# Writing a routed expert stage's output straight from its rows, with four tiles' expert numbers loaded at once

## The chip, the cores and the metric

One core of one Trainium2 chip runs the whole program. The metric is the device time of one execution in microseconds (us); the number to compare is the median over runs. PE is the tensor engine, DVE the vector engine, ACT the scalar engine, POOL the GpSimd engine, and SP the engine that issues nearly all plain DMAs.

## The reference, cut to what matters

`x` is 32 sequences of 256 tokens with 128 features. Two blocks follow each other, each behind a layer norm whose scale and shift come from a conditioning vector: a gated linear attention, and a block with latent attention and four experts.

```python
x = x + ga * attention_1(layernorm(x) * (1 + ca) + sa)
h = layernorm(x) * (1 + cb) + sb
# the second block, on h:
r = h + mla_attention(rmsnorm(h, norm1_w), ...)
a = rmsnorm(r, norm2_w)
top = argmax(a @ gate_w.T + gate_b)                  # one expert of four per token
y = relu(a @ W1[top].T + b1[top]) @ W2[top].T + b2[top]
out = x + gb * (r + y)                               # gb: 128 numbers per sequence
```

So the last step needs, for each token, the expert's result `y`, the sum `r`, the gate `gb` of its sequence and the first block's result `x`.

## The kernel before, in words

The kernel stands in stages that follow each other on every engine.

1. **First block** (to about 408 us). It leaves `x` in `x_res` in the core's own memory (SBUF), 64 tiles of 128 tokens.
2. **Batch stage** (about 408 to 1104 us). One turn of a software pipeline per sequence (`BATCH_TURNS`); the steps of eight sequences at different depths (`NORM` ... `ROUTE`) are interleaved by hand in eight slots `j`. `TAIL` adds the attention result (`r`, kept in `r_res`), norms it into `a2` and picks the expert. `ROUTE` is the scatter: POOL writes the 128 rows of a tile (128 features and the token's number, 129 floats) with an indirect DMA into `rows_dram`, each at its place in its expert's region; two such DMAs a turn (L1113). Every engine runs its instructions in the order written; semaphores order the engines. SP issues all other DMAs: `mod_bc`, the parts of queries and keys to `parts_dram` and back (`qs`, `ks`), and the row maxima to `negmax_dram` and back to `qs`.
3. **Expert stage** (about 1104 to 1284 us). After a short plan on DVE there are 68 tiles of up to 128 rows, each of one expert (`SORTED_TILES`; `TILE_TURNS`: turns 4 to 63 run in a hardware loop, four tiles to a round of it, the others are written out). A table in SBUF tells each tile's first row and expert. Turn `i` works at several depths: SP loads the rows of tile `i+3` (`LOAD`) after DVE has taken the token numbers of tile `i-1` (`to_ready`); PE transposes tile `i+1`, computes the second layer of tile `i-2` (`OUTPUT`) and then the first of tile `i` (`HIDDEN`). DVE copies the expert's weights and biases to fixed places, since only DVE reads at a computed address here: w1 and b1 for tile `i+1` (L1483, L1484), the numbers `to` (L1490), w2 and b2 for tile `i-1` (L1495, L1496). Each of the two pairs has its own load of the expert's number from the table into a register. ACT copies the result out of the accumulator (PSUM) to `ys` (L1245), and POOL scatters it to `y_dram` by token number (L1129). `to` of tile `n` waits until the scatter of tile `n-4` has landed (`y_out`).
4. **Output stage** (about 1284 us to the end). Sixteen turns of four tiles: SP loads `y` from `y_dram` and the gates from `rowmod_dram`, DVE makes `(y + r) * gb + x` in three steps (L1508, L1511, L1516), and SP stores to `out`.

The functions `place_biases`, `part_store`, `body`, `tile_body` and `out_body` are defined once per engine.

## Time and profile before

| | |
|---|---|
| median of three runs | 1330.22 us |
| lowest and highest | 1327.92 and 1331.62 us |
| the profiled execution's own time | 1331.87 us |
| its span in the profile, first to last instruction | 1330.1 us |
| mean granted clock of PE | 0.938 |
| busy share of the span: PE, DVE, ACT, POOL | 81%, 73%, 48%, 49% |

The span leaves out some 1.8 us of the execution around the first and last instruction. A busy share is a mean over four stages with different limits, so the stages are to be read apart. "PEld" is PE's weight load, which overlaps PE; a name with q (SPq) is an engine's instruction queue: DMA issues, register work and waits.

### The profile page before, as it was taken

What the parts mean: (1) busy time and instruction counts of PE and PEld (TensorE: products, weight loads), DVE (VectorE), ACT (ScalarE), POOL (GpSimd) and SP (SyncE); (2) the same over time, 40 slices, a digit from 0 to 9 for tenths busy, and PEclk for the clock granted to TensorE, in tenths of its full rate; (3) what the DMA queues carried; (4) which work ended last, traced back from release to release, by engine and by line L of the source; (5) the groups of instructions that cost most, each with busy time, mean ns of one, the idle gap of its engine ahead of it and who ended that gap; (6) DMA issues with size and microseconds to landing.
All of it is one profiled execution on the core that took longest, in us unless ns stands there. A gap on an engine that the chain in (4) does not pass through costs nothing.

```text
span 1330.1 us, 33978 instructions
## 1 busy us (share of the span) xinstructions
PE 1071.1 (81%) x9664; PEld 765.5 (58%) x9664; DVE 969.3 (73%) x2464; ACT 643.7 (48%) x1553; POOL 656.1 (49%) x1056
## 2 busy tenths in 40 slices
PE   3869999999952788888888888888888864999940
PEld 1446566565641465656565565656566544999940
DVE  2759999999844777877877878878788623555547
ACT  2334645546411366656556566566566541444420
POOL 0542322322225476777677677777776553444420
PEclk9879999999985799999999999999999986999985
DMA  7100000000002643433434434434344201121138
GB/s 218 42 4 6 8 8 4 8 5 7 9 4 57 124 101 81 104 93 91 101 85 102 95 90 100 97 84 101 91 93 100 49 15 37 55 59 55 55 109 231
DMA packets 112773, 92.47 MB, mean 70 GB/s; under 512 B 12739, under 2 KB 104547, under 8 KB 109318
## 3 DMA queue, kind: packets, MB, share of 16 engines
q1 hardware_dynamic: 108358, 82.75, 26.1%
q0 software_dynamic: 4352, 8.96, 2.0%
q8 instruction: 30, 0.49, 0.2%
q14 instruction: 33, 0.27, 0.1%
HBM read 51.44 MB, written 39.44 MB: 68 GB/s over the span
## 4 chain that ended last, share of the span: by engine, by line
PE 18%; issue 14%; POOL 12%; DMA 9%; DVE 7%; ACT 7%; SPq 1%; POOLq 1%; ACTq 1%; DVEq 0%
PE PS L1753 5%; PE PS L1740 5%; ACT pexp L1146 4%; DMA qs<-negmax_dram 4%; POOL rt L1066 3%; POOL rows_dram L1113 2%; POOL pexp L1044 2%; DMA o_sb<-y_dram 1%; DVE nm L1286 1%; PE PS L1750 1%; PE PS L1542 1%; ACT parts L1158 1%; DMA parts_dram<-parts 1%; DMA negmax_dram<-nT 1%; DVE parts L1357 1%
## 5 line engine op out<-in xcount | busy, mean ns | idle before, releaser
L1286 DVE TENSOR_REDUCE nm<-PS 128x2 f32<-128x512 f32 (+1 forms) x384 | 255.4, 683 | 77.2 <-PE PS L1582 44.3
L1146 ACT ACTIVATE pexp<-PS 128x512 f32<-128x512 f32 x384 | 214.1, 593 | 115.7 <-PE PS L1542 71.7
L1044 POOL TENSOR_SCALAR_AFFINE_SELECT pexp<-pexp 128x512 f32<-128x512 f32 x256 | 163.3, 638 | 113.9 <-ACT pexp L1146 112.6
L1129 POOL DMA_INDIRECT y_dram<-rt,to x68 | 66.1, 972 | 104.7 <-ACT rt L1245 79.4
L1565 PE MATMUL PS<-pexp,v 128*32 128x256 f32 (+1 forms) x2048 | 110.4, 333 | 1.3 <-ACT o_sb L1152 0.9
L1590 PE MATMUL PS<-ks,qs 128*128 128x256 bf16 x512 | 99.1, 276 | 0.0
L1542 PE MATMUL PS<-qs,ks 128*128 128x256 bf16 x512 | 83.3, 278 | 12.5 <-DMA qs<-negmax_dram 11.5
L1585 PE MATMUL PS<-above_sb,ident_b 128*128 128x256 bf16 x256 | 71.6, 280 | 23.7 <-DVE nm L1286 20.7
L1565 PEld LDWEIGHTS PS<-pexp,v 128*32 128x32 f32 x2048 | 53.8, 109 | 45.3 <-issue 19.2
L569 PE MATMUL PS<-qg_bd,kg 128*128 128x512 f32 x128 | 63.3, 618 | 17.5 <-DVE sg L434 17.0
L1753 PE MATMUL PS<-pexp 128*128 128x128 f32 x544 | 76.9, 285 | 0.0
L1113 POOL DMA_INDIRECT rows_dram<-a,row_at x64 | 64.8, 1013 | 23.2 <-issue 20.0
L1740 PE MATMUL PS<-o_sb,pexp 128*128 128x128 f32 x544 | 75.2, 281 | 0.0
L222 POOL TENSOR_SCALAR ln_ve<-ln_mv 128x4 f32<-128x4 f32 x16 | 3.7, 229 | 143.6 <-DVE ln_mv L370 143.6
L1158 ACT ACTIVATE parts<-rt 128x256 bf16<-128x256 f32 x64 | 26.7, 417 | 96.8 <-POOL rt L1066 96.7
L1250 ACT ACTIVATE pexp<-PS 128x512 f32<-128x512 f32 x68 | 40.6, 597 | 59.8 <-PE PS L1753 47.3
L1483 DVE COPY pexp<-w 128x512 f32 x68 | 32.9, 483 | 49.7 <-PE PS L1753 33.0
L238 POOL TENSOR_TENSOR x_res<-x_res,yg 128x512 f32 (+1 forms) x16 | 20.3, 1270 | 98.3 <-DVE yg L406 98.3
L1753 PEld LDWEIGHTS PS<-pexp 128*128 128x128 f32 x544 | 67.5, 195 | 0.0
L1740 PEld LDWEIGHTS PS<-o_sb,pexp 128*128 128x128 f32 x544 | 66.1, 192 | 0.4
L1542 PEld LDWEIGHTS PS<-qs,ks 128*128 128x128 bf16 x512 | 40.4, 98 | 43.8 <-issue 20.0
L320 ACT ACTIVATE sq<-PS 128x1024 f32<-128x1024 f32 x16 | 16.4, 1026 | 100.3 <-PE PS L599 100.3
(235 smaller groups left out, 2910.2 us busy)
## 6 DMA issues: line engine op xcount, KB each, us to landing
parts_dram<-parts SPq DMA_DIRECT2D x64, 192.0 KB, 2.1
qs<-parts_dram SPq DMA_DIRECT2D x32, 384.0 KB
ks<-parts_dram SPq DMA_DIRECT2D x32, 384.0 KB
parts_dram<-parts SPq DMA_DIRECT2D x64, 128.0 KB, 1.8
pexp<-rows_dram SPq DMA_DIRECT2D x68, 64.5 KB, 1.8
mod_bc<-rowmod_dram SPq DMA_DIRECT2D x32, 128.0 KB
parts_dram<-parts SPq DMA_DIRECT2D x64, 64.0 KB, 1.5
o_sb<-y_dram SPq DMA_DIRECT2D x16, 256.0 KB, 4.0
```

The source lines that it names most:

```text
L569: pe.matmul(PS[:, AB[j], :], kg[:, j * P:(j + 1) * P], qg_bd[:, j, :, :].rearrange("p h t -> p (h t)"), start=True, stop=True).then_inc(S[ ...
L1044: pool.affine_select(out=buf, in_=buf, compare_op=ALU.is_ge, fill=0.0, base=0, pattern=[[0, 4], [1, P]], channel_multiplier=-1).then_inc(S ...
L1113: pool.indirect_dma_start(rows_dram[:, :], bass.IndirectOffsetOnAxis(row_at[:, t:t + 1], 0), a2[s.par][:, t, :], None).then_inc(rows_out, 16)
L1129: pool.indirect_dma_start(y_dram[:, :], bass.IndirectOffsetOnAxis(to[n.c % 4][:, 0:1], 0), ys[n.c % 4][:, :], None).then_inc(y_out[n.c % 4 ...
L1146: act.activation(pexp[:, hg % 2, x * 512:(x + 1) * 512], PS[:, PB[g % 2], :], ACT.Exp, scale=float(MD) ** -0.5).then_inc(S["prob_ready"], 1)
L1286: dve.tensor_reduce(to, PS[:, XB[g % 2], :].rearrange("p (h k) -> p h k", h=heads), AX.X, ALU.max, negate=True)\
L1542: mm = pe.matmul(bank[:, c * T:(c + 1) * T], k[:, 4 * hg + 2 * x + c, 0:P], q[:, 4 * hg + 2 * x + c, :], start=True, stop=True)
L1565: mm = pe.matmul(PS[32 * c:32 * c + 32, OB, o], v1[s.par][:, kt, rd, e, c, :], pexp[:, hg % 2, pr], start=(kt == 0 and e == 0), stop=(kt = ...
L1585: pe.matmul(bank.rearrange("p (h k) -> p h k", h=2)[:, :, P:2 * P], ident_b[:, :], above[:, :].unsqueeze(1).broadcast_to([P, 2, P]), start ...
L1590: mm = pe.matmul(bank[:, c * T:(c + 1) * T], q[:, h, P:2 * P], k[:, h, :], start=False, stop=True, skip_group_check=True)
L1740: mm = pe.matmul(bank, hidT[n.par][:, m, :], w2_now[n.par][:, m, :], start=False, stop=(m == HT - 1))
L1753: mm = pe.matmul(PS[:, HB[n.par], m * P:(m + 1) * P], w1_now[n.par][:, m * P:(m + 1) * P], xsT[n.par][:, :], start=False, stop=True, skip_ ...
```

## The change

- A row in `rows_dram` grows from 129 to 513 floats (`ROW`): besides the 128 normed features and the token's number it holds `r` (`RES`), the gate `gb` (`GB`) and `x` (`XR`). DVE writes `r` into the row buffer `a2` instead of `r_res`; in each batch turn SP adds two DMAs, which fill the other two parts of `a2`, and the scatter waits for them and for `r`.
- In the expert stage SP issues a second DMA per tile, `REST`: 128 rows of 384 floats (`r`, gate, `x`). It has a load of the tile's first row from the table of its own.
- DVE, in place of ACT, takes the result out of PSUM: `y + r` (`prod`), then `* gb` (`gated`). POOL adds `x` and scatters to `out` itself, with a bounds check that drops the filler rows. `y_dram` and the whole output stage are gone.
- The experts' numbers of four tiles are loaded by one instruction per loop round. b1 and b2 lie side by side and are copied together (640 columns), and w2 in the same turn as w1, to four buffers. The buffers of the expert stage lie in the memory of `qs` and `ks` (so the order below shows the table and the new tiles as `qs`).
- Small ones: the filler rows have 513 floats as well; in the batch stage POOL scales `xn` in place, and ACT's two squares write their unused output to `a1` and `a2`.

```diff
+ROW = 4 * D + 1
+RES, GB, XR = D + 1, 2 * D + 1, 3 * D + 1
...
-        rows_dram = nc.dram_tensor("rows_dram", (NE * REGION + NE * P, D + 1), F32, kind="Internal").ap()
-        y_dram = nc.dram_tensor("y_dram", (B * T + 2 * NE * P, D), F32, kind="Internal").ap()
+        rows_dram = nc.dram_tensor("rows_dram", (NE * REGION + NE * P, ROW), F32, kind="Internal").ap()
+        out_rows = out.rearrange("b t d -> (b t) d")
...
@@ SP, batch turn, after the loads of qs and ks
+                if on_(LATE):
+                    s = i + LATE
+                    if not isinstance(s.n, int) or s.n > 2:
+                        sp.wait_ge(rows_out, 16 * TB * (s.n + -2))
+                    sp.dma_start(a2[s.par][:, :, GB:XR], rowmod_dram[bass.ds(s.n, 1), 3:4, :].broadcast_to([P, TB, D]))\
+                      .then_inc(gb_in[s.par], 16)
+                    sp.dma_start(a2[s.par][:, :, XR:ROW], x_res[:, bass.ts(s.n, TB), :]).then_inc(gb_in[s.par], 16)
...
@@ SP, tile turn
-                    sp.dma_start(xs[n.c % 4][:, :], rows_dram[bass.ds(at_row, P), :]).then_inc(tile_in[n.c % 4], 16)
+                    sp.dma_start(xs[n.c % 4][:, :], rows_dram[bass.ds(at_row, P), 0:D + 1]).then_inc(tile_in[n.c % 4], 16)
+                if on_(REST):
+                    n = i + REST
+                    rest_row = row(table[0:1, 0, bass.ds(n.n, 1)], mybir.EngineType.SP, NE * REGION + (NE - 1) * P)
+                    wait(sp, "ys_ready", n + -4)
+                    sp.dma_start(rest[n.c % 4], rows_dram[bass.ds(rest_row, P), RES:ROW]).then_inc(rest_in[n.c % 4], 16)
...
@@ POOL, batch turn: the scatter
                         wait(pool, "number_ready", s)
+                        wait(pool, "r_ready", s)
+                        pool.wait_ge(gb_in[s.par], 32 * (s.uses + 1))
...
@@ POOL, tile turn
+                    wait(pool, "gated_ready", n)
...
+                    pool.tensor_tensor(ys[n.c % 4], gated[n.c % 4], rest[n.c % 4][:, 2 * D:3 * D], ALU.add)\
+                        .then_inc(S["ys_ready"], 1)
                     wait(pool, "to_ready", n)
                     wait(pool, "ys_ready", n)
-                    pool.indirect_dma_start(y_dram[:, :], bass.IndirectOffsetOnAxis(to[n.c % 4][:, 0:1], 0),
-                                            ys[n.c % 4][:, :], None).then_inc(y_out[n.c % 4], 16)
+                    pool.indirect_dma_start(out_rows, bass.IndirectOffsetOnAxis(to[n.c % 4][:, 0:1], 0), ys[n.c % 4], None,
+                                            bounds_check=B * T - 1, oob_is_err=False).then_inc(y_out[n.c % 4], 16)
...
@@ DVE, tile turn
+                        if i.c % 4 == 0:
+                            experts["turn"] = four_rows(table[0:1, 1, bass.ds(n.n, 4)], mybir.EngineType.DVE, NE - 1)
+                        e_hid = experts["turn"][i.c % 4]
...
+                if on_(BACK):
+                    n = i + BACK
+                    wait(dve, "y_mm", n)
+                    dve.wait_ge(rest_in[n.c % 4], 16 * (n.k + n.c // 4 + 1))
+                    dve.tensor_tensor(prod[n.c % 4], PS[:, YB[n.par], 0:D], rest[n.c % 4][:, 0:D], ALU.add)\
+                       .then_inc(S["prod_ready"], 1)
...
+                    dve.tensor_tensor(gated[n.c % 4], prod[n.c % 4], rest[n.c % 4][:, D:2 * D], ALU.mult)\
+                       .then_inc(S["gated_ready"], 1)
...
@@ ACT, tile turn
-                    act.activation(ys[n.c % 4][:, :], PS[:, YB[n.par], 0:D], ACT.Copy).then_inc(S["ys_ready"], 1)
...
@@ the output stage, on SP and on DVE, is removed
```

On SP, in the expert stage's loop, one tile's instructions before (`pexp<-rows_dram` is the load of the tile's rows; ISA and REGISTER_ALU are register work; TENSOR_LOAD reads the table):

```order
L921 ISA
L921 TENSOR_LOAD table
L921 ISA x2
L996 ISA
L996 DMA pexp<-rows_dram 128x129
L898 REGISTER_ALU
```

The same place in the changed kernel (`qs<-rows_dram` is the new load of sum, gate and first result):

```order
L918 ISA
L918 TENSOR_LOAD qs
L918 ISA x2
L1004 ISA
L1004 DMA pexp<-rows_dram 128x129
L918 ISA
L918 TENSOR_LOAD qs
L918 ISA x2
L896 REGISTER_ALU
L1009 ISA
L1009 DMA qs<-rows_dram 128x384
L896 REGISTER_ALU
```

The whole sequence of register work, table load and DMA stands twice per tile now.

On DVE, in the same loop, from the copy of b1 to that of b2, before:

```order
L1484 COPY parts<-bias 96x512
L1487 ISA
L1489 ISA
L1490 CAST to<-pexp 128x1
L921 ISA
L921 TENSOR_LOAD table
L921 ISA x2
L898 REGISTER_ALU
L1495 ISA
L1495 COPY o_sb<-w2e 128x512
L1496 ISA
L1496 COPY parts<-bias 96x128
```

A whole tile in the changed kernel (`ks<-bias` both biases, `ks<-w2e` the second layer's weights, then the numbers, the add out of PSUM and the product):

```order
L896 REGISTER_ALU
L1490 ISA
L1490 COPY pexp<-w 128x512
L1492 ISA
L1492 COPY ks<-bias 96x640
L1493 ISA
L1493 COPY ks<-w2e 128x512
L1499 CAST qs<-pexp 128x1
L1504 TENSOR_TENSOR qs<-PS,qs 128x128
L1509 TENSOR_TENSOR qs<-qs 128x128
```

The table load has left the tile (one stands at the head of each loop round), a copy is gone, and an add and a product stand behind the cast.

## Rows read from the trace of the kernel before

**Rows 1.** The page: busy tenths in 40 slices, 33 us each

```profile
PE   3869999999952788888888888888888864999940
DMA  7100000000002643433434434434344201121138
```

**Rows 2.** Windows: length, busy us (instructions) of PE, PEld, DVE, ACT, POOL; clock; DMA share; GB/s

```profile
1140.00:1260.00 120.00, 119.05 (x1127) 114.73 (x1126) 68.42 (x256) 53.38 (x155) 50.02 (x52) 1.00 0.19 56
1285.00:1330.10 45.10, 0.00 (x0) 0.00 (x0) 32.76 (x48) 0.00 (x0) 0.00 (x0) 0.51 0.81 233
```

**Rows 3.** Groups, 1140 to 1260 us: busy us, mean ns, idle before

```profile
L1129 POOL DMA_INDIRECT y_dram<-rt,to x52 | 50.8, 977 | 71.3 <-ACT rt L1245 52.3 <-issue 18.2 <-DVE to L1490 0.9
...
L1483 DVE COPY pexp<-w 128x512 f32 x52 | 25.6, 492 | 35.4 <-PE PS L1753 23.6 <-issue 11.9
L1495 DVE COPY o_sb<-w2e 128x512 f32 x51 | 21.8, 427 | 16.2 <-PE PS L1740 10.1 <-issue 4.8
...
L1484 DVE COPY parts<-bias 96x512 bf16 x51 | 17.3, 339 | 0.0
...
L1245 ACT ACTIVATE rt<-PS 128x128 f32<-128x128 f32 x51 | 14.2, 278 | 23.1 <-PE PS L1740 23.1
...
L1496 DVE COPY parts<-bias 96x128 bf16 x51 | 9.4, 184 | 0.0
L1490 DVE CAST to<-pexp 128x1 uint32<-128x1 f32 x51 | 6.9, 135 | 0.5 <-DMA y_dram<-rt,to 0.5
```

**Rows 4.** Waits of SP's queue, 1140 to 1260 us: total, times, longest

```profile
SPq L898 <- DVE to L1490: 51.8, 51, 1.8
```

**Rows 5.** Timeline, end of the expert stage: start, length

```profile
1273.05 0.27 PE L1730 MATMUL PS<-ident_sb,pexp 128*128 128x128 f32 x1
...
1279.37 0.28 ACT L1245 ACTIVATE rt<-PS 128x128 f32<-128x128 f32 x1 [0.41 <-PE PS L1740]
1280.37 0.28 ACT L1245 ACTIVATE rt<-PS 128x128 f32<-128x128 f32 x1 [0.73 <-PE PS L1740]
1280.44 0.96 POOL L1129 DMA_INDIRECT y_dram<-rt,to  x1 [1.22 <-ACT rt L1245]
1281.70 0.96 POOL L1129 DMA_INDIRECT y_dram<-rt,to  x1 [0.30 <-issue]
1284.03 0.40 SPq L1007 DMA_DIRECT2D o_sb<-y_dram  x1
```

**Rows 6.** Groups by shape, 490 to 1060 us: busy us, mean ns

```profile
L1113 POOL DMA_INDIRECT rows_dram<-a,row_at x54 | 54.7, 1013 | 17.7 <-issue 17.7
...
L1085 POOL TENSOR_TENSOR r_res<-xc,mod_bc 128x256 f32 x21 | 15.4, 732 | 3.9 <-POOL xc L1082 3.7 <-ACT pexp L1146 0.2
...
L1297 DVE TENSOR_TENSOR on<-PS,rec 128x256 f32<-128x256 f32 x28 | 11.9, 424 | 1.0
...
L1055 POOL TENSOR_TENSOR nr<-nm,nparts 128x32 f32<-128x32 f32 x28 | 6.9, 245 | 2.2
...
L1337 DVE TENSOR_TENSOR place<-PS,nextrow 128x8 f32<-128x8 f32 x28 | 4.3, 155 | 0.0
```

**Rows 7.** Two lines of SP: ns min/median/max, first and last start

```profile
L996 SPq DMA_DIRECT2D pexp<-rows_dram x4: 332/341/374, 1114.4 to 1117.8; - x4
...
L951 SPq DMA_DIRECT2D mod_bc<-rowmod_dram x32: 367/373/1497, 406.9 to 990.0; - x32
```

**Rows 8.** The scatter L1129, all 68: issue to landing

```profile
DMA to landing us min/median/max: 2.2/2.3/3.7
```

**Rows 9.** The page, DMA issues: count, KB each, us to landing

```profile
pexp<-rows_dram SPq DMA_DIRECT2D x68, 64.5 KB, 1.8
```

**Rows 10.** Timeline of POOL at the start of the batch stage

```profile
411.05 0.72 POOL L1082 TENSOR_TENSOR xc<-xn,mod_bc 128x256 f32<-128x256 f32 x1 [4.05 <-DMA mod_bc<-rowmod_dram]
```

**Rows 11.** DMA view, 1103 to 1114 us, 40 slices of 0.275 us

```profile
GB/s 0 0 0 0 0 0 0 0 0 0 0 240 0 0 0 60 180 0 0 0 225 15 0 0 0 240 0 0 0 165 75 0 0 0 240 0 0 0 0 0
```

**Rows 12.** The page: the chain that ended last, shares by line

```profile
PE PS L1753 5%; PE PS L1740 5%; ACT pexp L1146 4%; DMA qs<-negmax_dram 4%; POOL rt L1066 3%; POOL rows_dram L1113 2%; POOL pexp L1044 2%; DMA o_sb<-y_dram 1%; DVE nm L1286 1%; PE PS L1750 1%; PE PS L1542 1%; ACT parts L1158 1%; DMA parts_dram<-parts 1%; DMA negmax_dram<-nT 1%; DVE parts L1357 1%
```

More of the change, by code:

```diff
@@ L688, in feed_forward_constants @@
     ones = sb("ones_sb", [P, P], BF16)
-    filler = sb("filler", [P, D + 2 * NE])
+    filler = sb("filler", [P, ROW - 1 + 2 * NE])
     token = sb("token", [P, B * TB])
@@ L802, in feed_forward @@
         onT = sb("onT", [P, T])
-        sqk = sb("sqk", [P, TB, D])
         s2 = sb("s2", [P, TB])
@@ L806, in feed_forward @@
         s2r = sb("s2r", [P, TB])
-        a2 = [sb(f"a2_{n}", [P, TB, D + 1]) for n in range(3)]
+        a2 = [sb(f"a2_{n}", [P, TB, ROW]) for n in range(3)]
         a2T = sb("a2T", [D, T])
@@ L859, in feed_forward @@
         mod_in = sem("mod_in")
-        gb_in = [sem("gb_in0"), sem("gb_in1")]
+        gb_in = [sem(f"gb_in{n}") for n in range(3)]
+        rest_in = [sem(f"rest_in{n}") for n in range(4)]
         rows_out = sem("rows_out")
@@ L915, in feed_forward, with four_rows @@
         PLANNED = 15
-        LOAD, ROWS, HIDDEN, SECOND, OUTPUT, BACK = 3, 1, 0, -1, -2, -2
-        GATHER = 2
+        LOAD, ROWS, HIDDEN, REST, OUTPUT, BACK = 3, 1, 0, 0, -2, -2
         def row(cell, engine, most):
             return nc.values_load(cell, engines=(engine,), min_val=0, max_val=most)
+        def four_rows(cells, engine, most):
+            return nc.values_load_multi_w_load_instructions(cells, engines=(engine,), min_val=0, max_val=most)[1]
         @block.sync
@@ L1125, in tile_body @@
                     n = i + BACK
+                    wait(pool, "gated_ready", n)
+                    if not isinstance(n.n, int) or n.n >= 4:
+                        pool.wait_ge(y_out[n.c % 4], 16 * (n.k + n.c // 4))
+                    apart(pool)
+                    pool.tensor_tensor(ys[n.c % 4], gated[n.c % 4], rest[n.c % 4][:, 2 * D:3 * D], ALU.add)\
+                        .then_inc(S["ys_ready"], 1)
                     wait(pool, "to_ready", n)
@@ L1480, in tile_body @@
                     n = i + ROWS
-                    e_hid = row(table[0:1, 1, bass.ds(n.n, 1)], mybir.EngineType.DVE, NE - 1)
+                    if isinstance(i.n, int):
+                        e_hid = row(table[0:1, 1, bass.ds(n.n, 1)], mybir.EngineType.DVE, NE - 1)
+                    else:
+                        if i.c % 4 == 0:
+                            experts["turn"] = four_rows(table[0:1, 1, bass.ds(n.n, 4)], mybir.EngineType.DVE, NE - 1)
+                        e_hid = experts["turn"][i.c % 4]
                     wait(dve, "hidT_mm", n + -2)
                     dve.tensor_copy(w1_now[n.par][:, :], w1[:, bass.ds(e_hid * HID, HID)]).then_inc(S["hidden_set"], 1)
-                    dve.tensor_copy(b1_now[n.par][:, :], bias3[:, bass.ds(e_hid * HID, HID)]).then_inc(S["hidden_set"], 1)
+                    wait(dve, "y_mm", n + -4)
+                    dve.tensor_copy(b_now[n.c % 4], bias3[:, bass.ds(e_hid * (HID + D), HID + D)]).then_inc(S["hidden_set"], 1)
+                    dve.tensor_copy(w2_now[n.c % 4], w2[:, bass.ds(e_hid * HT, HT), :]).then_inc(S["output_set"], 1)
                 if on_(HIDDEN):
```

128 lines of the change are left out of this document (43 added, 85 removed).

## The prediction

> **What bounds the kernel now.** I read the page first, for the stages. In its slices of 33 us [rows 1] PE is at 8 or 9 through the first block and the batch stage, falls to 6 and 4 in the 33rd and 34th (the pipeline drains, the tiles are planned), is at 9 through the expert stage and at 0 in the last slice and a half, where the DMA engines are busiest. The windows say the same in numbers [rows 2]: in the expert stage PE works 119.05 of 120 us at the full clock of 2.4 GHz, so there PE is the bound; in the last 45.1 us PE, ACT and POOL do nothing, DVE works 32.76 us and the DMA engines 81% of the time at 233 GB/s. That is the output stage, and nothing else runs beside it: it is pure length.
>
> Next, the groups in those 120 us [rows 3]. The counts lie between 51 and 52, so a tile takes 120 / 51.5 = 2.33 us. Of them DVE is busy 1.33, ACT 1.04, POOL 0.97 (their busy times [rows 2] by 51.5). The waits of SP's queue [rows 4]: it stood 51.8 us in 51 waits for DVE's `to`, 1.02 us per tile. So SP, which has one load per tile to issue, spends 2.33 - 1.02 = 1.31 us on it, nearly all in register work and the table load. This is the number to remember: a queue that is never counted as busy is more than half full.
>
> **What goes.** The output stage: `1284.03` is SP's first instruction in it and the span ends at 1330.1, 46.1 us [rows 5, 2]. ACT's copy, 0.28 us per tile [rows 3], goes too, but ACT had slack.
>
> **What the tile loop costs after.** Engine by engine.
>
> PE: the same matmuls, 2.33 us.
>
> DVE: w1 0.49, w2 0.43, `to` 0.135 [rows 3]. The joint bias copy: 512 columns take 339 ns and 128 take 184, so 0.40 ns a column, and 640 take 0.39. Add and product of 128 columns: 8 columns take 155 ns (out of PSUM), 256 take 424 [rows 6], so 128 take about 0.285 each; with 0.04 between them 0.61. Sum 2.06 us. What the register loads cost beside it is not shown alone; DVE's idle time put to "issue" before its two copies is 16.7 us in 120 [rows 3], 0.32 per tile with two loads per tile, so with one per four tiles between 0 and 0.32. DVE: 2.06 to 2.38.
>
> POOL: the add of 128 columns between 245 ns (32 columns) and 732 (256) [rows 6], 0.45 by their slope, and the scatter 0.98: 1.4 us. The bounds check is in no row; nothing below, and up to 0.9 us above would be hidden.
>
> SP: the load of before stays, 1.31. The second transfer has its own register work and table load. Lower bound: the first four loads, written out and unwaited, started 3.4 us apart over three steps, 1.13 each [rows 7]. Upper bound: 1.31, the looped one with the branch of the round in it. In the loop it has the register steps that the written-out ones lack, and longer rows issue in 373 ns instead of 332 [rows 7]; I take 1.27. SP: 1.31 + 1.27 = 2.58, call it **2.6 us per tile** (2.44 to 2.7). That is above PE's 2.33, so SP becomes the bound of the expert stage.
>
> A second limit lies close. DVE does `to` of tile n and then the add of tile n-2; `to` waits for the scatter of n-4. So from `to` to add, product, POOL's add, scatter, landing and `to` again two tiles pass. The loop: 0.135 + 0.285 + 0.04 + 0.285, POOL's add 0.45, launch of the scatter 0.79 (ACT's copy ended at 1279.65, the scatter began at 1280.44 [rows 5]), landing 2.3 [rows 8], hand-offs 0.3 in all (estimate: the last scatter, 1281.70, landed by 1284.0 and SP started at 1284.03 [rows 5]). Sum 4.6, or 2.3 per tile; with a landing 0.6 later it is 2.6 too.
>
> **The stage in time.** SP starts loading at 1114.4 [rows 7]. Turns up to 3 hold seven loads and four second transfers, written out: 11 x 1.13 = 12.4, to 1126.8. Sixty looped turns: 156, to 1282.8. The last load starts 0.8 later and lands 1.8 later [rows 9], 1285.4. PE then has, as before, the last tile's transpose to its last accumulator, 1273.05 to 1280.37 [rows 5], 7.3 us: 1292.7. Then add, product, POOL's add, launch and landing, 0.285 + 0.04 + 0.285 + 0.45 + 0.79 + 2.3 + 0.2 = 4.35: **1297.1**, where 1330.1 stood. That is -33.0: 46.1 gained, 13 given back, of which most is 60 x (2.6 - 2.33) = 16 less the slack that SP's early loads have.
>
> **What the stages ahead pay.** (a) The four filler writes ahead of the first `mod_bc` grow from 66 KB to 263 KB each. POOL waited 4.05 us for that `mod_bc` with nothing else running [rows 10], so the added 0.79 MB shows in full. At the output stage's 233 GB/s [rows 2] it is 3.4 us, at the 240 GB/s peak 3.3, at a rate above both less: I take +2.4, 0 to 3.4. (b) The last two row scatters and the pad scatters are four times as long; a 66 KB one shows as one slice of 240 GB/s [rows 11], so 263 KB take about 1.1 us instead of 0.3, +0.8 to its landing. It delays the start of the expert stage once, +0.7, and in the two or three drained turns at the end of the batch stage, where DVE waits for the landing, about +1.2 in all.
>
> The Trainium skill (DMA: Bandwidth & Descriptors, Anatomy of one DMA) fits such a DMA as 2.0 us plus its bytes at 436 GB/s. By it the landing would be 2.6 us instead of 2.15, +0.45 and not +0.8, and (b) would be about 1 us smaller; no row here has a scatter of that size, so both stay open.
>
> (c) The batch turns. POOL's scatter lies on the chain that ended last: L1113 has 2% of it, some 27 us, or 27 scatters of 1.01 us [rows 12, 6]. Two more waits and their register work stand ahead of the pair; I take 0.1 us in each of 28 turns, +3 (0 to 6). The scatter's own time on POOL: 1013 ns for rows of 516 bytes, 977 for 512 [rows 6, 3], both of 128 rows; it seems to go by rows, so +0 (the other end is a rival below). Traffic: 128 KB of gates, 128 KB of `x` and 393 KB more in the two scatters. SP issues the two new DMAs after the loads of `qs` and `ks` and ahead of the next parts, where it waits anyway. The transfer back of the row maxima is 4% of the chain [rows 12], and the scatter's data mostly land before it; +1 (0 to 6). DVE's sum goes to another place at the same cost.
>
> Sum: -33.0 + 2.4 + 0.7 + 1.2 + 3 + 1 = -24.7. The profiled execution took 1331.87, 1.8 over its span, and lies 1.65 over the median, so the sum stands against the span's 1330.1, which is as good as the median of 1330.22: **1305.5 us**.
>
> **Rivals.**
> - *PE stays the bound.* SP's second transfer comes cheaper than 1.02 us, or its table load overlaps. For: SP's 1.31 has never been seen twice in a row. Against: 1.13 unwaited. The loop then takes PE's 2.33, 16 us less minus the slack, and the end is near **1293**.
> - *The landing loop decides.* The second load moves 197 KB per tile on the same engines as the scatter. If landings go from 2.3 to 3.3 (3.7 was the longest [rows 8]), the loop takes 5.6 / 2 = 2.8 per tile, 60 x 0.2 = +12: **1317**. The Trainium skill (same page, Queues, rings and completion order) has each DMA engine switch between queues only after a whole packet; by it a scatter's part can wait behind a packet of the load, which is this mechanism.
> - *The batch stage pays more.* The DMA engines are at 3 to 4 tenths there [rows 1] and get 40% more bytes; if the maxima come 0.3 us later and POOL's scatter takes 0.2 us longer, it is 28 x 0.3 + 56 x 0.2 = +20: **1325**.
> - *Slower: POOL's scatter goes by bytes.* If a row of 2052 bytes costs four of 516, a scatter takes 4 us instead of 1; with POOL on the chain in each turn that is 64 x 3 = +192: **1498**. It decides from 25 / 64 = 0.4 us per scatter on. For it: no row has long rows; against: 512 and 516 bytes cost by rows.
>
> **How the numbers follow.** SP-bound as summed 0.50, PE-bound 0.12, landing loop 0.15, batch stage pays more 0.13, scatter by bytes 0.07, nothing moves 0.03. The range 1290 to 1325 leaves out the last two and the tails. A measurement of this kernel can tell 0.3%, 4 us. Faster by more 0.89, within 0.03, slower by more 0.08.
>
> **What would show it.** Right: no DMA into `out` from SP; SP's waits for `to` near nothing in the tile loop and its DMA issues 2.6 us apart in pairs; PE idle about a tenth there, ended by the load of rows; the turns of the batch stage longer by 0.1 to 0.2 us. Wrong: PE still at 119 of 120 us; DVE's `to` waiting for scatters; a scatter of rows over 1.4 us on POOL.

## The result: slower by 1.6%

The changed kernel takes **1352.41 us** (median of four runs, 1348.56 to 1354.38) against 1330.34 us for the kernel before beside it: ratio 1.016, 95% interval 1.0143 to 1.0177. The forecast was 1305.5, faster; the sign is wrong and the time lies outside the range. One kernel of the experiments (loads ahead, add on DVE, late fill) needs a word on states: two of its ten executions ran at a granted clock of 0.73 and 0.64 and took 1423 and 1572 us; its ratio leaves them out, and its median is 1332.35 with them and 1331.8 without.

The slices of the page after, against [rows 1]: the empty tail of PE is gone, but PE now stands at 8 where it had 9, and the DMA engines are busier from the 15th slice on, but for the last.

```profile
PE   3869999999943798888888888888888754888885
DMA  7100000000004554654655554655655313333432
```

A window of the expert stage after, in the columns of [rows 2]:

```profile
1140.00:1260.00 120.00, 104.98 (x893) 99.75 (x893) 63.97 (x241) 30.62 (x80) 69.63 (x79) 0.93 0.40 108
```

PE works 105 of 120 us instead of 119, with 893 instructions instead of 1127, and the granted clock is 0.93 instead of 1.00. By its busy time no engine there is full.

When the row scatters (L1111), the first row loads (L1004) and the last scatters (L1133) stood, from three lines of the kernel after (ns min/median/max, first and last start in us):

```profile
L1111 POOL DMA_INDIRECT rows_dram<-a,row_at x64: 956/972/1219, 528.7 to 1115.5; - x64
...
L1004 SPq DMA_DIRECT2D pexp<-rows_dram x68: 332/333/367, 1130.6 to 1325.0; - x68
...
L1133 POOL DMA_INDIRECT out<-qs x68: 989/992/1292, 1142.4 to 1343.0; - x68
```

and the row scatter of the kernel before, for the same purpose; its first load and last scatter are in [rows 7] and [rows 5]:

```profile
L1113 POOL DMA_INDIRECT rows_dram<-a,row_at x64: 954/971/1212, 525.1 to 1105.8; - x64
```

From these the span divides into three pieces. "Forecast" is the same piece worked out of the prediction's own terms.

| piece, us | before | forecast | after |
|---|---|---|---|
| to the first row load | 1114.4 | 1122.7 | 1130.6 |
| first row load to last scatter (the stage) | 167.3 | 180.2 | 212.4 |
| last scatter to the end | 48.4 | 2.5 | 7.2 |
| span | 1330.1 | 1305.4 | 1350.2 |

So of 44.8 us between forecast and result 32.2 lie in the expert stage, 7.9 ahead of it, 4.7 behind it. The stage goes at (1343.0 - 1142.4) / 67 = 2.99 us a tile; the forecast had 2.6 and the kernel before 2.35.

Who waits there, from the waits of the kernel after, 1150 to 1340 us (total us, times, longest):

```profile
DVE qs L1499 <- DMA out<-qs: 44.6, 37, 2.6
...
DVE pexp L1490 <- issue: 36.5, 16, 2.6
...
PE PS L1746 <- DVE ks L1492: 21.1, 14, 2.0
```

The first is the copy of the row numbers (`to`) waiting for an earlier scatter's landing. The second is DVE standing 2.3 us, once in a round of four tiles, with nothing to wait for: the four-number load. The third is PE, waiting at just those places for the bias copy that comes behind. The timeline of the same kernel across one such place (start, length, idle before; weight loads and most other lines left out):

```profile
1203.33 0.29 DVE L1509 TENSOR_TENSOR qs<-qs 128x128 f32<-128x128 f32 x1
...
1204.25 1.11 PE L1736 MATMUL PS<-ks,pexp 128*128 128x128 f32 x8
...
1206.16 0.43 DVE L1490 COPY pexp<-w 128x512 f32 x1 [2.53 <-issue]
...
1206.96 0.38 PE L1746 MATMUL PS<-one,ks 96*128 96x128 bf16 x4 [1.60 <-DVE ks L1492]
...
1207.18 1.85 PE L1749 MATMUL PS<-pexp 128*128 128x128 f32 x8
```

DVE's last work ends at 1203.62 and its next begins at 1206.16; PE runs dry for 1.60 us behind it. And the eight matmuls after it take 1.85 us instead of 1.11: from 1207.0 to 1210.6 the granted clock is 0.55, about the lower of the two levels (1.2 GHz), right after PE's idle time. The lower clock is not what sets the pace: from 1150 to 1260 us it is 0.92 here and 1.00 in the kernel with sum and gate first (below), which keeps the four-number load and goes at nearly the same pace, 2.97 us a tile. What DVE's queue did, from the line of the four-number load in the kernel after, and from the line of single loads in the kernel before:

```profile
L922 DVEq FUSED_REGOPS  x60: 183/186/190, 1144.2 to 1314.8; - x60
...
L922 DVEq TENSOR_LOAD <-qs x15: 960/966/1061, 1143.1 to 1312.9; - x15
```

```profile
L921 DVEq TENSOR_LOAD <-table x136: 297/304/562, 1108.6 to 1276.4; - x136
```

One number takes 0.30 us, four take 0.97, and the register work of four numbers follows in one piece, 4 x 0.19 and gaps (one every 0.27 us or so). Little is saved per number, and all of it stands in one place. The Trainium skill (Runtime: NRT & Kernel Launch, Instruction fetch mechanics) puts register loads from HBM at some 200 ns per register even in bulk; this table lies in SBUF, and the trace agrees all the same: (0.97 - 0.30) / 3 = 0.22.

### The profile page after: what moved, and what is told of

Its sections match the earlier page's. It is cut to its first block and busy times, and to the rows that moved or that the text cites. A ratio compares the mean times of both kernels' runs of the same rounds, so it can differ in the third digit from the quotient of the medians.

```text
span 1350.2 us, 34295 instructions
## 1 busy us (share of the span) xinstructions
PE 1085.4 (80%) x9664; PEld 777.5 (58%) x9664; DVE 956.0 (71%) x2484; ACT 623.9 (46%) x1485; POOL 708.9 (53%) x1124
## 5 line engine op out<-in xcount | busy, mean ns | idle before, releaser
L1133 POOL DMA_INDIRECT out<-qs x68 | 71.6, 1054 | 60.4 <-issue 41.4
L1581 PE MATMUL PS<-above_sb,ident_b 128*128 128x256 bf16 x256 | 71.5, 279 | 24.8 <-DVE nm L1285 22.2
L1749 PE MATMUL PS<-pexp 128*128 128x128 f32 x544 | 82.5, 299 | 0.0
L1736 PE MATMUL PS<-ks,pexp 128*128 128x128 f32 x544 | 80.2, 294 | 0.0
L1111 POOL DMA_INDIRECT rows_dram<-a,row_at x64 | 64.9, 1014 | 28.5 <-issue 23.0
L1749 PEld LDWEIGHTS PS<-pexp 128*128 128x128 f32 x544 | 72.5, 207 | 0.0
L1736 PEld LDWEIGHTS PS<-ks,pexp 128*128 128x128 f32 x544 | 71.1, 204 | 1.0
L1128 POOL TENSOR_TENSOR qs<-qs 128x128 f32<-128x128 f32 x68 | 45.8, 674 | 44.3 <-DVE qs L1509 43.0
L1538 PEld LDWEIGHTS PS<-qs,ks 128*128 128x128 bf16 x512 | 40.2, 98 | 44.8 <-issue 20.1
L555 PE MATMUL PS<-wvg,hT 128*128 128x512 f32 x128 | 62.7, 635 | 1.2 <-DVE og L475 0.9
```

What stands on the lines that cost most here:

```text
L1111: pool.indirect_dma_start(rows_dram[:, :], bass.IndirectOffsetOnAxis(row_at[:, t:t + 1], 0), a2[s.par][:, t, :], None).then_inc(rows_out, 16)
L1133: pool.indirect_dma_start(out_rows, bass.IndirectOffsetOnAxis(to[n.c % 4][:, 0:1], 0), ys[n.c % 4], None, bounds_check=B * T - 1, oob_is_e ...
L1538: mm = pe.matmul(bank[:, c * T:(c + 1) * T], k[:, 4 * hg + 2 * x + c, 0:P], q[:, 4 * hg + 2 * x + c, :], start=True, stop=True)
L1581: pe.matmul(bank.rearrange("p (h k) -> p h k", h=2)[:, :, P:2 * P], ident_b[:, :], above[:, :].unsqueeze(1).broadcast_to([P, 2, P]), start ...
L1736: mm = pe.matmul(bank, hidT[n.par][:, m, :], w2_now[n.c % 4][:, m, :], start=False, stop=(m == HT - 1))
L1749: mm = pe.matmul(PS[:, HB[n.par], m * P:(m + 1) * P], w1_now[n.par][:, m * P:(m + 1) * P], xsT[n.par][:, :], start=False, stop=True, skip_ ...
```

## The experiments

The expectations call DVE VectorE, PE TensorE, ACT ScalarE, POOL GpSimd and SP SyncE. The sixteen runs are four groups of four, each on one chip with the kernel before beside it. Where no other kernel is named, an edit is made to the changed kernel. "Stage" is first row load to last scatter, read from each profile. The unaltered changed kernel was profiled for the result above and in the second and fourth group, with a stage of 212.4, 213.1 and 212.0; in the first and third group it was not run.

### One edit at a time

**Single loads, that of the next tile behind this tile's copies** (the first of a round of four stands ahead of its own).

```diff
-                            experts["turn"] = four_rows(table[0:1, 1, bass.ds(n.n, 4)], ...)
-                        e_hid = experts["turn"][i.c % 4]
+                            experts[0] = row(table[0:1, 1, bass.ds(n.n, 1)], ...)
+                        e_hid = experts[i.c % 4]
...
                     dve.tensor_copy(w2_now[n.c % 4], ...)
+                    if not isinstance(i.n, int) and i.c % 4 < 3:
+                        experts[i.c % 4 + 1] = row(table[0:1, 1, bass.ds((n + 1).n, 1)], ...)
```

> Only the number loads of VectorE change: instead of one load of four tiles' expert numbers at the head of each round of four tiles, each tile's number is loaded alone, and that of the next tile right behind this tile's copies. Theory (the round of four tiles takes 12.1 us because VectorE stands for about 2.4 us at the four-number load while nothing is left for it to do, and this stands in series with the loop row's number copy, sum, product, add, scatter, landing): the stall goes to about 0.5 us a round, the round to about 10.2, 64 tiles save some 30 us, and the kernel takes about 1322. Rival (the loop over the landing sets the pace alone, and VectorE's stall lies in its slack): the gaps move, the round stays at 12, 1350. Rival (SyncE's two row loads are the bound): 1350 also.

**Single loads ahead of the tile's own copies** (`e_hid = row(...)` in each turn, as before).

> Undoes one part: VectorE loads each tile's expert number by itself ahead of that tile's copies, as the kernel before did, instead of four at the head of a round. Theory (a load of four numbers costs 2.4 us of standing still once in four tiles; a single one costs about 0.35 to 0.5 each): nearly the same sum per round, 1.4 to 2.0 against 2.4, but spread, so that each falls into the copy's landing wait at least in part: 1335 to 1345. Rival (four numbers at once save time as meant: 4 x 0.5 against one load): slower, 1360.

**Sum and gate ahead of the row-number copy:** on DVE the block `if on_(BACK)` is written before the block `if on_(HIDDEN)`.

> Only VectorE's order changes: sum and gate of tile n-2 stand ahead of the row-number copy of tile n, not behind it, so that the copy's wait for the scatter of tile n-4 does not hold up the sum of tile n-2. Theory (the loop over the landing holds two tiles, 4.8 us, with VectorE's 2.4 us stall in it once in four tiles): the loop then spans more than two tiles, the landing is hidden, what is left is VectorE's own work and stall, about 2.65 a tile, so 1352 - 68*0.4 = 1325 to 1332. Rival (the stall alone, the landing waits only fill slack): 1348 to 1352. Rival (TensorE waits for the weight copies, which then come later): slower than 1355.

**The second row load on ACT's queue.**

```diff
@@ SP, tile turn
-                if on_(REST):
-                    ...
-                    sp.dma_start(rest[n.c % 4], ...)
@@ ACT, tile turn, last
+                if on_(REST):
+                    rest_row = row(table[...], mybir.EngineType.Activation, ...)
+                    wait(act, "ys_ready", n + -4)
+                    act.dma_start(rest[n.c % 4], ...)
@@ ACT, ahead of the first tile turn
+            act.wait_ge(plan, PLANNED)
...
```

> Only the queue of the second row load changes: the number of the tile's first row and the load of its last three parts are issued from ScalarE, behind its Relu, instead of SyncE. Theory of the forecast (SyncE's two loads of 1.3 us each are the bound of a tile, 2.6): the tile falls toward VectorE's 2.3, 1352 toward 1330. Rival (VectorE's stall and the loop over the landing set 3.0 a tile): no change within 5 us, since SyncE waits anyway; or a few us slower, as ScalarE's work comes later behind its own register load.

| edit | time, us | against before (95%) | stage | a tile |
|---|---|---|---|---|
| none (the result above, not of this group) | 1352.41 | 1.0143 to 1.0177 | 212.4 | 2.99 |
| single loads, behind the copies | 1346.88 | 1.0083 to 1.0117 | 198.9 | 2.80 |
| single loads, ahead of the copies | 1339.44 | 1.0026 to 1.0060 | 190.2 | 2.67 |
| sum and gate first | 1358.47 | 1.0177 to 1.0211 | 210.2 | 2.97 |
| second load on ACT | 1368.51 | 1.0244 to 1.0278 | 219.7 | 3.10 |

In this group the first row load stood at 1139 to 1141 us instead of 1130.6, though the code ahead of it is that of the changed kernel; so the stages are compared, not the totals. Some 5 of these 9 us are there at the last row scatter (1120.7 to 1122.4 us, against 1115.5), the rest lies in the landing behind it. Both ways of single loads help, by 13 and 22 us, less than the 30 expected of the first. The order on DVE alone does next to nothing (2 us where 20 to 27 were expected), and SP relieved alone costs 7 us: beside the stall the forecast's bound of SP is not the bound. Why harm, from the line of ACT's row copy in that kernel:

```profile
L1242 ACT ACTIVATE pexp<-PS x68: 277/278/279, 1143.1 to 1348.4; 128x128 f32<-128x128 f32 x68
its engine sat idle before it (us, times) until:
  issue: 31.8, 41
  PE PS L1730: 31.8, 4
  POOL qs L1123: 18.2, 23
```

ACT's copy for PE now stands behind the second load's wait for POOL's add of an earlier tile, 23 times, and behind its register work, 41 times.

What held the first of these at 2.80 is in its timeline (DVE `to` L1501, gate L1511, bias and w2 copies L1492 and L1493, POOL add L1128, scatter L1133):

```profile
1201.50 0.15 DVE L1501 CAST qs<-pexp 128x1 uint32<-128x1 f32 x1 [0.88 <-DMA out<-qs]
...
1201.80 0.99 POOL L1133 DMA_INDIRECT out<-qs  x1 [0.86 <-issue]
1202.00 0.29 DVE L1511 TENSOR_TENSOR qs<-qs 128x128 f32<-128x128 f32 x1
...
1202.56 0.58 DVE L1492 COPY ks<-bias 96x640 bf16 x1
...
1202.82 0.96 POOL L1128 TENSOR_TENSOR qs<-qs 128x128 f32<-128x128 f32 x1
1203.06 0.41 DVE L1493 COPY ks<-w2e 128x512 f32 x1
...
1204.64 0.99 POOL L1133 DMA_INDIRECT out<-qs  x1 [0.86 <-issue]
...
1207.13 0.15 DVE L1501 CAST qs<-pexp 128x1 uint32<-128x1 f32 x1 [1.01 <-DMA out<-qs]
```

Two readings fit. The landing loop: from `to` at 1201.50 over gate, add, launch, scatter and landing to the `to` two tiles on at 1207.13 are 5.63 us, 2.81 a tile. Or POOL's own chain, back to back from scatter to scatter: 0.99 + 0.03 + 0.96 + 0.86 = 2.84. In both the add is 0.96 us. The lines of the add in this kernel and in the one with loads ahead of the copies:

```profile
L1128 POOL TENSOR_TENSOR qs<-qs x68: 446/760/974, 1149.2 to 1337.0; 128x128 f32<-128x128 f32 x68
```

```profile
L1128 POOL TENSOR_TENSOR qs<-qs x68: 442/445/761, 1150.4 to 1329.2; 128x128 f32<-128x128 f32 x68
```

The same add takes 445 or 760 ns by what DVE does beside it: in the first the weight copies follow the gate at once and lie over the add, in the second a number load stands between them. The Trainium skill (SBUF — State Buffer, Who interferes with whom) has DVE and POOL share one pair of ports as an exclusive lock, so the second to come waits; here the add ended at 1203.78, after the copies it lay beside (the last of them to 1203.47), and the bias copy took 0.58 us where it takes 0.32 with no add beside it. This fits the kernel with the longer DVE chain being the faster one; no run changes only the overlap, so it is argued and not shown.

### What stands behind the stall

The two readings were to be told apart by the single loads behind the copies **and** sum and gate first, which takes the landing out of the two-tile loop but leaves POOL's chain. It has one more wait, at the end:

```diff
             turns(pool, tile_body, *TILE_TURNS)
+            for n in range(4):
+                pool.wait_ge(y_out[n], 16 * (SORTED_TILES // 4))
```

> Single number loads behind the copies, and sum and gate ahead of the row-number copy on VectorE; GpSimd also waits at its program's end until all scatters have landed. In the kernel with the number loads alone a tile took 2.8 us, and both GpSimd's own chain (add 0.97, 0.86 to the launch, scatter 0.99: 2.82) and the loop over the landing (5.6 for two tiles) fit that. Theory 1, GpSimd's chain is the bound: the tile stays at 2.8, first load to last scatter 195 to 200, kernel 1344 to 1350. Theory 2, the loop over the landing: it is gone from two tiles, the tile falls to about 2.5, stage 178, kernel 1325. End: if GpSimd's closing drain of 7.2 us waits for scatters under way, it shrinks to a fifth and the end does not move; if it is a fixed price, the end moves later by the landing, 2.3.

The next two have the add on DVE (`dve.tensor_tensor(ys..., gated..., rest[...][:, 2 * D:3 * D], ALU.add)` behind the gate, and none on POOL), with each place of the number load; SP's four spare fills are issued in turn 3 of the batch stage, whose turns count from -4 (the "late fill").

> The last add moves from GpSimd to VectorE, number loads single and behind the copies, and SyncE's four spare fills are issued after seven of the batch stage's turns instead of ahead of them. Theory (GpSimd's add, 0.45 alone and 0.97 beside VectorE's copies, in series with launch and scatter, is the second bound after the number stall): GpSimd falls to 1.85 a tile, the loop over the landing to 4.6 for two tiles, VectorE to some 2.4; a tile takes about 2.45, the stage 175 instead of 199, and the start gives back 2 to 4 us: 1318 to 1325, faster than the kernel before. Rival (VectorE, with 0.29 more and its waits in series, is the bound at 2.7): 1335.

> As the one with the add on VectorE and late spare fills, but each tile's number is loaded alone ahead of its copies, as in the kernel before. Theory: VectorE's chain per tile (number 0.6, copies 1.2, row number, sum, gate, add with their gaps 1.2) is then 2.9 to 3.0 and the bound: stage 200, kernel about 1345, slower than with the loads behind the copies by 20. Rival (the load lies in the wait for the first layer's matmuls, which VectorE has anyway): the same as the other within 5 us.

> The changed kernel again, unaltered, beside the other kernels of this group: 1352 within 3 us. In the first group of kernels, whose batch stage is that of the changed kernel, the first row load of the expert stage stood at 1139 to 1140 instead of 1130.6. If that is the hour or the chip, it stands late here too, and the stages are to be compared from their own first load.

| edit | time, us | against before (95%) | stage | a tile |
|---|---|---|---|---|
| none, again | 1353.48 | 1.0139 to 1.0182 | 213.1 | 3.01 |
| loads behind, sum and gate first | 1328.91 | 0.9975 to 0.9998 | 187.9 | 2.62 |
| loads behind, add on DVE, late fill | 1324.97 | 0.9937 to 0.9969 | 190.6 | 2.68 |
| loads ahead, add on DVE, late fill | 1332.35 | 0.9993 to 1.0014 | 193.4 | 2.71 |

The order that gave 2 us beside the stall gives 11 without it (198.9 to 187.9, across two chips), about half of what theory 2 said. DVE's waits of `to` for a scatter, 32.0 us between 1160 and 1300 us in the kernel with the loads behind alone, are down to 1.9, so the landing loop is gone. But this does not rule out POOL's own chain. Its two lines in those 140 us, first without and then with sum and gate first:

```profile
L1133 POOL DMA_INDIRECT out<-qs x50 | 51.8, 1036 | 44.8 <-issue 44.8
L1128 POOL TENSOR_TENSOR qs<-qs 128x128 f32<-128x128 f32 x50 | 36.7, 735 | 8.2 <-DVE qs L1511 6.9 <-issue 0.4
```

```profile
L1133 POOL DMA_INDIRECT out<-qs x53 | 54.5, 1028 | 47.4 <-issue 38.8 <-DVE qs L1507 8.7
L1128 POOL TENSOR_TENSOR qs<-qs 128x128 f32<-128x128 f32 x54 | 34.0, 630 | 5.1 <-DVE qs L1514 3.8
```

Beside its work and the gap ahead of each scatter POOL stood only 8.2 and 5.1 of 140 us, so it was nearly full in both, and the new order also shortened its add from 735 to 630 ns in the mean. Of the 0.18 us a tile gained, some 0.10 is this shorter add; how the gain divides between the two readings is open. The add on DVE gives 8 or somewhat more: this profile is of the longest of the kernel's five executions, 4.8 us over their median. Its time of 1325.0 lies at the end of the 1318 to 1325 expected, but its tile does not reach 2.45, nor does that of the other kernel reach 2.5: something at 2.6 lies under both. Of the two places of the number load the one ahead was expected to cost 20 us and cost 7, of which 3 in the stage.

The control's first load stood at 1131.8, so the late start of the first group is not in the code. On the chip of the next group the kernel with narrow rows started at 1114.6, against 1114.4 in the profile of before, and those with wide rows at 1140 to 1144: **the wide rows cost 16 us ahead of the expert stage in one place and 26 or more on another chip.** The unaltered changed kernel was not run in the two groups with the late start, so whether it is the chip or the hour is not shown.

### The stall alone, and what lies at 2.6

**The kernel before with one edit:** its first-layer number comes from a four-number load at the round's head.

```diff
-                    e_hid = row(table[0:1, 1, bass.ds(n.n, 1)], mybir.EngineType.DVE, NE - 1)
+                    if isinstance(i.n, int):
+                        e_hid = row(table[0:1, 1, bass.ds(n.n, 1)], mybir.EngineType.DVE, NE - 1)
+                    else:
+                        if i.c % 4 == 0:
+                            experts["turn"] = four_rows(table[0:1, 1, bass.ds(n.n, 4)], mybir.EngineType.DVE, NE - 1)
+                        e_hid = experts["turn"][i.c % 4]
```

> The kernel before with one edit alone: in the loop's rounds VectorE loads the first layer's expert numbers of four tiles at once at the round's head, as the changed kernel does (the second layer's number stays a load of its own). Theory (VectorE stands for about 2.4 us at the load, is less than one tile ahead of TensorE, and TensorE cannot catch up, since it is busy 119 of 120 us): about 1.0 to 1.5 us more in each of 15 rounds, first load to last scatter 182 to 190 instead of 167.3, kernel 1345 to 1352. Rival (in this kernel VectorE has slack enough and the forecast's price of 0 to 0.3 a tile was right): 1329 to 1333.

Then the edits in combination: with the second load on ACT, with the add on DVE, with both.

> Single number loads behind the copies, sum and gate first on VectorE, and the last three parts of the rows loaded from ScalarE's queue. With the first two alone a tile takes 2.62 and SyncE issues a load every 1.2 to 1.3 us. Theory (SyncE's two loads, the forecast's bound, are what is left once the stall and the landing are gone): the tile falls to 2.35 to 2.45, stage 172, kernel about 1313. Rival (GpSimd's add, 0.86 and scatter are the bound at 2.6, or ScalarE's wait for the last add delays the row copy and TensorE, as when this edit was alone): 2.6 or more, 1328 to 1345.

> Single number loads behind the copies, sum, gate and now also the last add on VectorE, ahead of the row-number copy. Theory (GpSimd's chain of add, launch and scatter was the bound at 2.62): it falls to 1.85 and the tile to 2.4 to 2.45: stage 175, kernel 1316. Rival (SyncE's two loads): stays at 2.6, 1327. Rival (VectorE itself, 2.5 to 2.7 with the add): 1327 to 1332.

> All four: single number loads behind the copies, sum, gate and add first and on VectorE, the rest of the rows loaded from ScalarE's queue. If SyncE and GpSimd are both near 2.6, only this one falls below: theory 2.35 to 2.4 a tile, TensorE's own pace, stage 170, kernel 1308 to 1314. Rival (VectorE with the add): 2.5 to 2.6, 1322 to 1328.

| kernel | time, us | against before (95%) | stage | a tile |
|---|---|---|---|---|
| before, with the four-number load | 1354.97 | 1.0148 to 1.0182 | 191.0 | 2.70 |
| loads behind, sum and gate first, second load on ACT | 1337.02 | 1.0019 to 1.0042 | 188.7 | 2.65 |
| the same, add on DVE instead | 1336.17 | 1.0016 to 1.0039 | 187.6 | 2.63 |
| the same, both | 1326.52 | 0.9939 to 0.9972 | 177.7 | 2.48 |

The first row settles the main point. In the old kernel, which has no second load, no add on POOL and no wide row, this edit alone costs 22 us (before beside it 1332.64) and 23.7 us of stage, a little over the 1345 to 1352 and the stage of 182 to 190 expected. Its waits, 1140 to 1260 us, show the pattern of the changed kernel:

```profile
DVE pexp L1494 <- issue: 27.0, 11, 2.5
...
PEld PS L1749 <- issue: 20.6, 11, 2.1
PE PS L1749 <- DVE parts L1507: 18.3, 11, 1.8
```

Eleven stalls in eleven rounds, 2.5 us each, and 1.7 us of PE's time lost by each.

The other three are a case of two bounds at one height: take SP's second load away, nothing (187.9 to 188.7); take POOL's add away, nothing (187.6); take both, 10 us. The 187.9 is from another chip, but the three kernels of this group stand on one, and the queues say the same, from 1160 to 1300 us. With the add on DVE alone, SP's queue shows not one wait, as in the kernel with neither edit. With the second load on ACT alone, SP waited 67.4 us, but POOL stood only 4.4 us beside its work and the gaps. With both, SP waited 61.2 us and POOL 68.9 us for DVE. The theories had stages of 172, 175 and 170: the first two failed and their rivals, no gain from one edit alone, held; the last missed by 8 us. SP's cadence in the kernel with loads behind and sum and gate first, from its timeline (L1004 and L1009 are the two loads):

```profile
1202.84 0.33 SPq L1009 DMA_DIRECT2D qs<-rows_dram  x1
...
1204.14 0.33 SPq L1004 DMA_DIRECT2D pexp<-rows_dram  x1
...
1205.38 0.33 SPq L1009 DMA_DIRECT2D qs<-rows_dram  x1
...
1206.68 0.33 SPq L1004 DMA_DIRECT2D pexp<-rows_dram  x1
```

1.30, 1.24, 1.30: a pair in 2.54 us, close to the forecast's 1.31 + 1.27 = 2.58, where the stage's mean is 2.62. SP's bound was there, hidden by the stall and level with POOL's.

### Ahead of the stage, and the sum of the edits

> The changed kernel once more, unaltered, beside the others of this group. 1352 if the first row load stands at 1131, 1360 if this chip lands the wide rows as late as those of the groups where it stood at 1139 to 1144.

**No gate and `x` loads in the loop of the batch stage.**

```diff
-                if on_(LATE):
+                if on_(LATE) and isinstance(i.n, int) and (i + LATE).n < 3:
...
-                    if not isinstance(s.n, int) or s.n > 2:
-                        sp.wait_ge(rows_out, 16 * TB * (s.n + -2))
...
-                        pool.wait_ge(gb_in[s.par], 32 * (s.uses + 1))
+                        pool.wait_ge(gb_in[s.par], 32)
```

> The changed kernel without its two loads a turn in the batch stage: the gate row and the first result are loaded into the three buffers in the first three turns only, so later rows carry those of the first batches (the output's sum and gate are then of other batches). Row scatters keep their width. Forecast: the wide rows' traffic alone costs nothing a turn and the wait for the loads is what makes the 0.13 a turn: first to last row scatter shrinks by 4, and the landing of the last scatters and pads stays: kernel 4 us faster than the control. Rival (half of the added traffic, 263 of 526 KB a turn, is what slows landings): row scatters land in 3.0 to 3.5 instead of 4.5, pads in 6 instead of 8, and the kernel is 6 to 10 faster. Rival (both are hidden): within 1.

**All four edits and the late fill**, and the same with the number loads ahead:

> All edits together: single number loads behind the copies, sum, gate and add first and on VectorE, the rest of the rows loaded from ScalarE, spare fills after seven turns. Stage as in the kernel without the late fill, 178; the start 8 earlier at the first row scatter, of which 2 are left at the last: 27 to 30 below the control, so 1323 to 1325 where the control has 1352.

> The same, but each tile's number is loaded ahead of its copies instead of behind those of the tile before. With the add on VectorE, VectorE's work is 1.9 to 2.2 of the tile's 2.5, and the load of 0.6 now stands in series with it: 2.7 a tile, stage 190, 10 to 14 slower than v_all_late_fill. Rival (the load lies in the wait for TensorE, as when it was alone, where it beat the other place by 9): equal or faster.

| edit | time, us | against before (95%) | first load | stage | a tile |
|---|---|---|---|---|---|
| none, again | 1356.18 | 1.0178 to 1.0212 | 1133.1 | 212.0 | 3.00 |
| no gate loads | 1355.36 | 1.0169 to 1.0203 | 1130.5 | 214.1 | 3.02 |
| all edits, late fill | **1315.54** | 0.9878 to 0.9913 | 1129.7 | 175.8 | 2.46 |
| all edits, loads ahead | 1337.40 | 1.0029 to 1.0063 | 1133.2 | 197.0 | 2.78 |

Without the gate loads the last row scatter comes at 1115.1 instead of 1117.1 and the pads land in 7.8 instead of 8.3 us: 2.6 us at the first load, no more than the three profiles of the unaltered kernel with the early start differ there (1130.6 to 1133.1). The total is 0.8 us shorter, which the third reading had: both are hidden. The bulk of the late landing is the scatters' own.

With all edits the changed kernel takes 1315.54, 1.0% faster than the kernel before and 3.0% faster than the change as it stood (1356.18 beside it). That is 41 us where 27 to 30 were expected, 36 of them in the stage. The number loads ahead of the copies cost 21 us of stage here, where 14 at most were expected. The same choice was the better one by 9 with the add on POOL, and cost 3 with the add on DVE and `to` first (second group): the place of the load has no price of its own, it depends on what else stands in DVE's turn. PE is close to its own pace again, window 1160 to 1280 us of this kernel:

```profile
1160.00:1280.00 120.00, 116.11 (x1064) 109.65 (x1062) 93.93 (x339) 42.01 (x97) 49.53 (x49) 1.00 0.48 132
```

## Why the prediction was wrong, point by point

1. **DVE's number loads: the step that failed.** The prediction took DVE's idle time at its copies and said "with one per four tiles between 0 and 0.32" a tile. It priced a *mean*. The load of four and its register work leave DVE idle for 2.5 us in one piece. DVE holds two buffers of w1 and so is at most a tile ahead of PE, and PE, 119 of 120 us busy, cannot catch up. Alone, this costs 23.7 us of stage; taken out of the changed kernel it gives back 22.2. The prediction says that the cost of the register loads "is not shown alone", but the trace of before has it: 0.30 us for one number, in the line of L921 above.
2. **SP as the bound, 2.6 a tile.** The number was right (2.54 in a pair), its place was not: the stage ran at 2.99, and SP relieved alone gained nothing. It took effect at 2.62, when the stall and the landing were gone, and there together with POOL.
3. **The landing loop, 4.6 us.** The right list of parts, two of them too small: the add 0.96 beside DVE's copies where 0.45 was taken, and 0.53 from the gate's end to the add, most of it waiting for POOL's scatter; landing and hand-off 2.49 behind the scatter's start. Together 5.63, so 2.8 a tile. The prediction's own sign of being wrong, `to` waiting for scatters, came: 44.6 us of it in the kernel after. The rival "landing loop decides" had the pace of 2.8, but from landings of 3.3, and those did not come (median 2.7, at most 3.1); that its number fits is luck.
4. **POOL, 1.4 a tile.** The prediction used the 0.79 us ahead of a scatter in the loop, but not in POOL's own sum: add, launch and scatter are 0.45 + 0.86 + 0.99 = 2.3, and 2.8 beside DVE's copies.
5. **Limits set side by side.** Each was compared with 2.6 and the largest taken. Here a stall once a round, a loop over two tiles and two full queues took turns, so that the worth of an edit hung on the others: the stall removed alone gave 13 or 22 us of stage, the order alone 2, SP's second load alone -7, and all of them together 36 (212.0 to 175.8, on one chip).
6. **Ahead of the stage, 16.2 instead of 8.3.** (a) The filler writes: POOL's wait for the first `mod_bc` grew from 4.05 us [rows 10] to 8.83, +4.8 where 2.4 was taken and 3.4 was the top; at the first row scatter 3.6 of it are left. The late fill shows how little the start counts: with it (second group) the first row scatter comes 8.9 us earlier than in the unaltered kernel, the last one 2.1. (c) The turns and the drained turns, from the first row scatter to the last: 6.1 against 5.2, nearly right. (b) The last scatters and pads: from last row scatter to first load 15.1 us, before 8.6, so **+6.5 where 0.7 was taken**. The first wait for `mod_bc`, the pads' landing, and the DMA engines from 1113 to 1133 us (40 slices of 0.5 us) in the kernel after:

```profile
416.17 0.72 POOL L1078 TENSOR_TENSOR xn<-xn,mod_bc 128x256 f32<-128x256 f32 x1 [8.83 <-DMA mod_bc<-rowmod_dram]
```

```profile
L1118 POOL DMA_INDIRECT rows_dram<-filler,pad_at x4: 957/960/1252, 1116.7 to 1120.5; - x4
...
DMA to landing us min/median/max: 5.2/7.6/9.0
```

```profile
GB/s 0 0 0 0 0 213 312 0 386 140 189 337 0 369 156 181 312 33 115 164 90 90 66 0 0 0 0 0 0 0 0 0 0 0 0 0 0 114 19 76
```

The prediction priced one scatter's bytes at a peak rate of 240 GB/s. That figure is no rate: in [rows 11] a scatter of 66 KB that falls whole into one slice of 0.275 us reads 240, and here slices reach 386. What the prediction left out is that six scatters of 263 KB follow each other within 6 us: their 1.58 MB move from 1115.5 to about 1124.5, some 9 us behind the last row scatter's start, where the six small ones of before were done in 7. Behind that nothing moves for some 5 us until SP's wait for the pads ends near 1129.6; before it was under 1 us. Of the 6.5 us some 2 lie in the moving of the bytes and some 4 behind it, and the cause of these stays open. The Trainium skill's fit (DMA: Bandwidth & Descriptors, Anatomy of one DMA: 2.0 us plus bytes at 436 GB/s) gives 2.6 us for one; in the turns of the batch stage a row scatter of this size landed in 4.4 (median; before 2.4), so the measurement decides.

7. **The end, +4.7.** The removed output stage had hidden POOL's closing drain. In the kernel after, and in the one where POOL first waits for all landings:

```profile
L749 POOLq DRAIN  x1: 7169/7169/7169, 1342.8 to 1342.8; - x1
```

```profile
L749 POOLq DRAIN  x1: 5940/5940/5940, 1321.4 to 1321.4; - x1
```

It takes 5.9 us with nothing under way, so most of it is a fixed price here, and the wait ahead of it only moved the end later (8.5 us from last scatter to end, against 7.2). The kernel before had it too, 7.4 us long from 1281.2 on, beside 45 us of output stage.

8. **Right:** PE's, DVE's and SP's durations, near enough; a scatter on POOL goes by rows, not bytes (972 ns with 2052 bytes a row), so the rival of 1498 fell; the output stage's 46.1 us did go. Against them stand 45.1 us more in the expert stage, 16.2 ahead of it and 4.9 at the end (7.2 from last scatter to end, where 2.3 lay between it and the output stage): 20.1 slower in sum.

What stays open: how the last 0.1 us a tile between 2.46 and 2.35 is made up, why the pads' last completion comes 5 us after the last bytes, and why wide rows start the stage still later in two of the groups; none was tried.

## What to carry to other kernels

Price a batched load or wait as one piece at its place, against how far its engine runs ahead, not as a mean per item. When two or three limits lie within 10% of each other, undoing one can tell nothing; change them together or measure the cadence of each queue. Before removing a stage, list what ran hidden beside it: drains, landings and queued DMAs are late next.

## What the runs showed of the hardware

- A register load of four table values takes 0.97 us, of one 0.30, and each value costs about 0.27 us of register work behind it (kernel after and before, DVE's queue).
- POOL's add of 128x128 takes 0.445 us at its shortest and up to 0.976 where DVE's copies lie beside it (kernel after).
- POOL stands 0.86 us between an add and its scatter in nearly every tile, before a scatter that waits for nothing else.
- POOL's closing drain takes 5.9 us with all scatters landed and 7.2 to 7.9 otherwise.
- The unaltered kernel with wide rows started its expert stage at 1131 to 1133 us in three profiles, and kernels with the same batch stage at 1139 to 1144 on two other chips; the one with narrow rows started at 1114.4 and, on one of those two chips, at 1114.6.
